# Transposing the softmax maxima in the bank of the values' products, and issuing the K, V and logit projections in smaller groups

## What was changed

The transpose of the maxima no longer goes to `ps_misc` but to the bank of the values' products, `ps_pv`. It waits there for the copy of the output of an older head (`s_oT`) in place of `free_misc`, and the first product with the values waits for its eviction (`s_mT`). The tile `mb` grows from 32 to 128 columns, of which the last 96 are zero, and the transpose takes all 128. The projection V of a unit is done and evicted by half units, at places -10 and at -7 and -6, instead of whole at -7. K is done in four steps at -2, -1, 1 and 2 instead of two steps of two at -1 and 1. The logits are done and evicted by half units at two successive places, for all but the last three units. Semaphore counts follow.

```diff
     mx = sb("mx", [P, 2, 16])
-    mb = sb("mb", [P, 2, 2, 16], BF16)
+    mb = sb("mb", [P, 2, P], BF16)
     mT = sb("mT", [32, 2, P], BF16)
...
     ps_pv = lent_ps("ps_pv", [P, SEQ])
-    misc_b = ps_misc[:, :].bitcast(BF16)
+    pv_b = ps_pv[:, :].bitcast(BF16)
...
+    def logits_at(c, do):
+
+        place = places_of(c)["logits"]
+        if c < NU - 3:
+            return {place: [lambda: do(0)], place + 1: [lambda: do(1)]}
+        return {place: [lambda: do(0), lambda: do(1)]}
+
     def between_halves(place):
...
-            def v_out():
-                act.wait_ge(s_proj, 4 * a + 1)
+            def v_out(t):
+                act.wait_ge(s_proj, 5 * a - 1 + t)
                 if a >= 6:
                     act.wait_ge(s_vs, 8 * (a // 2 - 2))
-                at = 2 * (a % 6)
-                act.activation(v_all[:, at:at + 2], ps_misc[:, 0:UT].rearrange("p (t f) -> p t f", t=2),
-                               ACT.Copy, scale=gate[:, 3:4]).then_inc(s_v, 1)
+                act.activation(v_all[:, 2 * (a % 6) + t], ps_misc[:, 0:P], ACT.Copy, scale=gate[:, 3:4]).then_inc(s_v, 1)
             def k_out():
-                act.wait_ge(s_proj, 4 * a + 2)
+                act.wait_ge(s_proj, 5 * a + 1)
                 if a > 0:
             def q_out(j):
-                act.wait_ge(s_proj, 4 * a + (4, 3)[j])
+                act.wait_ge(s_proj, 5 * a + (3, 2)[j])
                 act.activation(qf[:, 2 * j:2 * j + 2], ps_misc[:, :].rearrange("p (q t) -> p q t", q=2),
...
-            return {-12: [lambda: xnT_out(0)], -11: [lambda: xnT_out(1)], -7: [v_out], 1: [k_out], 7: [lambda: q_out(1)],
+            return {-12: [lambda: xnT_out(0)], -11: [lambda: xnT_out(1)], -10: [lambda: v_out(0)],
+                    -6: [lambda: v_out(1)], 2: [k_out], 7: [lambda: q_out(1)],
                     7.5: [lambda: exp_q(1)], 8.5: [lambda: below(1)], 12: [lambda: relu_q(1)], 15: [lambda: q_out(0)],
...
-            def exp_logits():
-                act.wait_ge(s_lg, c + 1)
-                act.activation(rt[:, 0], ps_misc[:, 0:2 * E].rearrange("p (t e) -> p t e", t=2), ACT.Exp,
-                               scale=-1.0).then_inc(s_el, 1)
+            def exp_logits(t):
+                act.wait_ge(s_lg, 2 * c + (t + 1 if c < NU - 3 else 2))
+                act.activation(rt[:, 0, t], ps_misc[:, t * E:(t + 1) * E], ACT.Exp, scale=-1.0).then_inc(s_el, 1)
             at = places_of(c)
-            return {at["T"][0]: [lambda: xn2T_out(0)], at["T"][1]: [lambda: xn2T_out(1)], at["logits"]: [exp_logits]}
+            return {at["T"][0]: [lambda: xn2T_out(0)], at["T"][1]: [lambda: xn2T_out(1)]} | logits_at(c, exp_logits)
...
                     act.wait_ge(s_mrow[(k + 1) % 4], 16 * MROWS * times)
-                act.activation(mT[:, (k + 1) % 2], misc_b[0:32, 0:P], ACT.Copy).then_inc(s_mT, 1)
+                act.activation(mT[:, (k + 1) % 2], pv_b[0:32, 0:P], ACT.Copy).then_inc(s_mT, 1)
...
                         at(8 * k + p)
-                        if p == 2 and runs(g, 1, NG + 1):
+                        if p == (3 if alone(g) else 2) and runs(g, 1, NG + 1):
                             mT_out(g, k)
...
                 relu_of(1, j)
-            for task in unit2[-7]:
-                task()
+            for p in (-10, -6):
+                for task in unit2[p]:
+                    task()
             for a in range(2):
...
         def constants_of():
-            gated(s_cst, 4)
+            gated(s_cst, 5)
             gated(s_const, 16 * 5)
...
                     dve.wait_ge(s_mTp, g - 2)
-                dve.tensor_reduce(mb[:, j, 0], mx[:, j].unsqueeze(2), AX_X, ALU.max, negate=True).then_inc(s_mh, 1)
+                high, low = mb[:, j, 0:16], mb[:, j, 16:32]
+                dve.tensor_reduce(high, mx[:, j].unsqueeze(2), AX_X, ALU.max, negate=True).then_inc(s_mh, 1)
                 dve.wait_ge(s_mh, g)
-                dve.scalar_tensor_tensor(mb[:, j, 1], mx[:, j], -1.0, mb[:, j, 0], ALU.mult, ALU.subtract).then_inc(s_mb, 1)
+                dve.scalar_tensor_tensor(low, mx[:, j], -1.0, high, ALU.mult, ALU.subtract).then_inc(s_mb, 1)
...
             dve.memset(ones[:], 1.0).then_inc(s_cst, 1)
+            dve.memset(mb[:], 0.0).then_inc(s_cst, 1)
             dve.memset(cnt[:], 0.0).then_inc(s_cst, 1)
...
-            def a_v():
-                free_misc()
-                if a == 0:
-                    pe.wait_ge(s_w, 16 * 5)
-                pe.wait_ge(s_xnT, 2 * a + 2)
-                for t in range(2):
-                    for i in range(DC):
-                        mm = pe.matmul(ps_misc[:, t * P:(t + 1) * P], xnT[:, i, t * P:(t + 1) * P],
-                                       w_sb[:, i, D + P:D + 2 * P], start=(i == 0), stop=(i == DC - 1))
-                mm.then_inc(s_proj, 1)
-                set_free(s_v, a + 1)
+            def a_v(t, steps):
+
+                if steps[0] == 0:
+                    free_misc()
+                    pe.wait_ge(s_xnT, 2 * a + t + 1)
+                for i in steps:
+                    mm = pe.matmul(ps_misc[:, 0:P], xnT[:, i, t * P:(t + 1) * P], w_sb[:, i, D + P:D + 2 * P],
+                                   start=(i == 0), stop=(i == DC - 1))
+                if steps[-1] == DC - 1:
+                    mm.then_inc(s_proj, 1)
+                    set_free(s_v, 2 * a - 1 + t)
...
-            def a_k(part):
-
-                if part == 0:
+            def a_k(i):
+
+                if i == 0:
                     free_misc()
-                    if isinstance(a, int) and a == 0:
-                        pe.wait_ge(s_w, 16 * 5)
                     pe.wait_ge(s_xnT, 2 * a + 2)
-                for i in (0, 1) if part == 0 else (2, 3):
-                    mm = pe.matmul(ps_misc[:, 0:UT], w_sb[:, i, D:D + P], xnT[:, i], start=(i == 0), stop=(i == DC - 1))
-                if part == 1:
+                mm = pe.matmul(ps_misc[:, 0:UT], w_sb[:, i, D:D + P], xnT[:, i], start=(i == 0), stop=(i == DC - 1))
+                if i == DC - 1:
                     mm.then_inc(s_proj, 1)
...
-            return {-12: [lambda: a_T(0)], -11: [lambda: a_T(1)], -7: [a_v], -1: [lambda: a_k(0)], 1: [lambda: a_k(1)],
+            return {-12: [lambda: a_T(0)], -11: [lambda: a_T(1)], -10: [lambda: a_v(0, (0, 1, 2, 3))],
+                    -7: [lambda: a_v(1, (0, 1))], -6: [lambda: a_v(1, (2, 3))],
+                    -2: [lambda: a_k(0)], -1: [lambda: a_k(1)], 1: [lambda: a_k(2)], 2: [lambda: a_k(3)],
                     5: [lambda: a_q(1, 0)], 6: [lambda: a_q(1, 1)], 7: [lambda: a_q(1, 2)],
...
-            def c_logits():
-                if isinstance(c, int) and c == 0:
+            def c_logits(t):
+                if c == 0 and t == 0:
                     pe.wait_ge(s_eb, 48)
-                free_misc()
-                pe.wait_ge(s_xn2T, 2 * c + 2)
-                for t in range(2):
-                    for i in range(DC):
-                        mm = pe.matmul(ps_misc[:, t * E:(t + 1) * E], xn2T[:, i, t * P:(t + 1) * P], rw_sb[:, i],
-                                       start=(i == 0), stop=(i == DC - 1))
+                if t == 0 or c < NU - 3:
+                    free_misc()
+                pe.wait_ge(s_xn2T, 2 * c + t + 1)
+                for i in range(DC):
+                    mm = pe.matmul(ps_misc[:, t * E:(t + 1) * E], xn2T[:, i, t * P:(t + 1) * P], rw_sb[:, i],
+                                   start=(i == 0), stop=(i == DC - 1))
                 mm.then_inc(s_lg, 1)
-                set_free(s_el, c + 1)
+                set_free(s_el, 2 * c + t + 1)
...
             at = places_of(c)
-            return {at["T"][0]: [lambda: c_T(0)], at["T"][1]: [lambda: c_T(1)], at["logits"]: [c_logits],
-                    between_halves(at["rank"]) if c < NU - 3 else at["rank"]: [c_rank]}
+            return {at["T"][0]: [lambda: c_T(0)], at["T"][1]: [lambda: c_T(1)],
+                    between_halves(at["rank"]) if c < NU - 3 else at["rank"]: [c_rank]} | logits_at(c, c_logits)
...
                         pe.wait_ge(s_oT, g - 2)
+                    pe.wait_ge(s_mT, min(g, NG))
                     pe.wait_ge(s_vs, g - 1)
             def max_T(g, k):
-                free_misc()
+
+                if g >= 3:
+                    pe.wait_ge(s_oT, g - 2)
                 pe.wait_ge(s_mb, g)
-                pe.transpose(misc_b[0:32, 0:P], mb[:, (k + 1) % 2].rearrange("p a n -> p (a n)"), identb[:]).then_inc(s_mTp, 1)
-                set_free(s_mT, g)
+                pe.transpose(pv_b[:, 0:P], mb[:, (k + 1) % 2], identb[:]).then_inc(s_mTp, 1)
...
                         at(8 * k + p)
-                        if p == 2 and runs(g, 1, NG + 1):
+                        if p == (3 if alone(g) else 2) and runs(g, 1, NG + 1):
                             max_T(g, k)
...
             set_free(s_xnT, 1)
-            pe.wait_ge(s_cst, 6)
-            for a, at in ((2, (-12, -11)), (0, (23, 28, 29)), (2, (-7, -1))):
+            pe.wait_ge(s_cst, 7)
```

(9 more changed lines are left out.)

## The program it belongs to

```python
x = x + attn(layernorm(x))        # x: 8 x 512 x 512, float32
x = x + moe(layernorm(x))

def attn(x):                      # D_MODEL 512, N_QUERY 4, N_HEAD 8, D_HEAD 16, D_KV 128
    q, k, v = x @ Wq.T, x @ Wk.T, x @ Wv.T
    scores = einsum('bsqhd,bthd->bqhst', q, k) / sqrt(16)
    a_dot = einsum('bqhst,bthd->bsqhd', softmax(scores), v)
    sigma_q = elu(q)
    a_mem = sigma_q @ memory / (sigma_q @ memory_norm)
    w = sigmoid(memory_weight)
    return a_dot * (1 - w) + a_mem * w

def moe(x):                       # 4096 tokens, 16 experts of width 192, top 4, and a shared one
    scores = sigmoid(x @ router_w.T)
    idx = top_k(scores + e_bias, 4)
    ...
```

## Baseline

| | |
|---|---|
| runs | 1868.16, 1880.38, 1884.12 us |
| median | 1880.38 us |
| the profiled execution | 1878.89 us, span 1877.1 us |
| TensorE busy | 1784.7 us, 95% |
| VectorE busy | 1145.0 us, 61% |
| ScalarE busy | 880.2 us, 47% |
| GpSimd busy | 924.6 us, 49% |

### Its profile

The page is one execution under the profiler, slowest core; times in us unless marked ns, Lnnn a source line. Parts: engine busy times, 40 slices in busy tenths (PEclk is TensorE's granted clock), DMA queues, the critical chain, the costliest instruction groups (busy, mean ns, idle before and its releaser), DMA issues. The chain is left out here.

```text
span 1877.1 us, 35163 instructions
## 1 busy us (share of the span) xinstructions
PE 1784.7 (95%) x8536; PEld 901.2 (48%) x8537; DVE 1145.0 (61%) x2171; ACT 880.2 (47%) x1726; POOL 924.6 (49%) x1127
## 2 busy tenths in 40 slices
PE   6799999999999999999999889899999999999995
PEld 5444454444454444544433345455555555555542
DVE  5567778787878787787788726433343333343433
ACT  2257766776676767667776642122211222211210
POOL 3424546676676667666555356033333333333341
PEclk9799999999999999999999989999999999999998
DMA  5422325344344534453345279898898888898889
GB/s 192 117 75 54 87 81 154 93 115 139 103 119 124 156 99 107 129 143 85 105 136 168 99 236 352 255 198 154 160 168 161 157 159 158 161 167 159 163 178 254
DMA packets 255899, 277.76 MB, mean 148 GB/s; under 512 B 57889, under 2 KB 184097, under 8 KB 253025
## 3 DMA queue, kind: packets, MB, share of 16 engines
q0 software_dynamic: 40880, 106.96, 27.1%
q1 hardware_dynamic: 151600, 127.10, 25.3%
q10 hardware_dynamic: 63296, 42.24, 8.3%
HBM read 145.65 MB, written 135.74 MB: 150 GB/s over the span
## 5 line engine op out<-in xcount | busy, mean ns | idle before, releaser
L995 DVE TENSOR_REDUCE mx<-ps_max 128x2 f32<-128x1024 f32 x512 | 618.3, 1220 | 175.3 <-PE ps_max L1205 160.5
L734 ACT ACTIVATE prob<-ps_exp 128x512 f32<-128x512 f32 x992 | 567.5, 598 | 147.9 <-PE ps_exp L1219 129.9
L1977 PE MATMUL ps_gu<-wts_sb,xT 128*128 x1152 | 399.4, 490 | 1.3 <-issue 1.3
L1219 PE MATMUL ps_exp<-qs,ks 98*128 98x512 bf16 x992 | 379.2, 383 | 19.0 <-ACT prob L734 16.6
L1205 PE MATMUL ps_max<-ks,qs 96*128 96x512 bf16 x1024 | 309.5, 384 | 10.7 <-DMA ks<-qk_parts 6.1
L1728 ACT ACTIVATE gs<-ps_gu 128x192 f32<-128x192 f32 x176 | 58.4, 332 | 520.1 <-PE ps_gu L1977 258.4
L1977 PEld LDWEIGHTS ps_gu<-wts_sb,xT 128*128 128x128 f32 x1152 | 209.7, 190 | 161.6 <-issue 46.5
L1676 POOL DMA_INDIRECT out<-yt,idx x72 | 111.7, 1551 | 355.5 <-ACT yt L1738 272.7
L1247 PE MATMUL ps_pv<-prob,vs 128*32 128x512 f32 x2048 | 252.8, 607 | 2.9 <-issue 2.9
L1219 PEld LDWEIGHTS ps_exp<-qs,ks 98*128 98x128 bf16 x992 | 96.7, 97 | 195.2 <-ACT prob L734 82.4
L1886 DVE SCALAR_TENSOR_TENSOR hid<-ps_gu,wsel,gs 128x192 f32<-128x192 f32 (+2 forms) x216 | 68.4, 345 | 173.4 <-ACT gs L1728 133.1
(11 more groups left out here) (196 smaller groups left out, 1997.6 us busy)
## 6 DMA issues: line engine op xcount, KB each, us to landing
xt<-rows_by_expert SPq DMA_DIRECT2D x296, 64.0 KB
dnr_sb<-in_dnr SPq DMA_DIRECT2D x144, 128.0 KB
xt<-rows_by_expert ACTq DMA_DIRECT2D x280, 64.0 KB
qk_parts<-parts POOLq DMA_DIRECT2D x112, 120.0 KB, 3.7
qs<-qk_parts SPq DMA_DIRECT2D x64, 192.0 KB, 3.1
wts_sb<-in_wts ACTq DMA_DIRECT2D x12, 1024.0 KB, 8.2
x_sb<-in_x SPq DMA_DIRECT2D x16, 512.0 KB
qs<-qk_parts SPq DMA_DIRECT2D x64, 128.0 KB, 3.2
```

The lines of the kernel that those rows point to most:

```text
L734: act.activation(prob[:, s, q], ps_exp[:, q % 2], ACT.Exp, scale=SCALE).then_inc(s_exp, 1)
L995: dve.tensor_reduce(mx[:, k % 2, 4 * s + 2 * p:4 * s + 2 * p + 2], ps_max[:, p], AX_X, ALU.max).then_inc(s_maxd, 1)
L1219: pe.matmul(ps_exp[:, q % 2], ks[0:ROWS + MROWS, kk, s * P:(s + 1) * P], qs[0:ROWS + MROWS, kk, q], start=True, stop=True).then_inc(s_sc, 1)
L1977: mm = pe.matmul(ps_gu[:, i, 0:2 * I], xT[:, i, d], w, start=(d == 0), stop=(d == DC - 1))
```

## Measured

New time over old: 0.9857, so faster.

| | before | after |
|---|---|---|
| median | 1881.71 us (4 runs, 1868.16 to 1884.12) | 1851.88 us (4 runs, 1850.78 to 1852.56) |
| profiled span | 1877.1 us | 1849.4 us |
| TensorE busy | 1784.7 us | 1765.4 us |
| VectorE busy | 1145.0 us | 1144.6 us |
| ScalarE busy | 880.2 us | 883.9 us |

The ratio is 0.9857 (95% interval 0.9817 to 0.9898): the kernel is 1.4% faster. The forecast was 1869 us with a range from 1850 to 1884 us, so the time lies in the range, 1.9 us from its edge, and the gain is about two and a half times the forecast one. A gain of more than 1% had been given a chance of 0.26, and a time within 1% of before 0.66.

The account below looks back on a forecast made before the run. In attention it took the tensor engine to set the pace, visibly idle only 11.1 us from 200 to 900 us. 1880.4 - 9.6 - 4 + 3 + 1 = 1870.8 us, said as 1869 us, range 1850 to 1884 us.

Parts of the forecast that it names:

- That the padding saves 9.6 us by itself: Attention: padding the transpose of the maxima to 128 columns saves 0.15 us per head, 64 times, 9.6 us.
- That the narrow shape costs time on the way in and out: Transpose of the maxima: part of its extra 0.25 us of tensor time is the price of entering and leaving 32 columns.
- Spreading, 4 us: Attention: V, K and logits in shorter groups starve the exponentials less, saving a quarter of some 16 us of waits, 4 us.
- The transpose's wait for the shared bank, 0 us: Transpose of the maxima: its 4.3 us in ten waits for the key copy are mostly hidden, so removal gains 0 us.
- New waits for the exponentials, 3 us back: Attention: more tensor speed turns partly into new waits for the exponentials, whose engine is near its limit: 3 us lost.
- Ahead of the loop, 1 us lost: Ahead of the loop: one more round trip and the longer clear cost about 1 us.
- The way to slower: Output transposes in three of four heads: 48 waits of 0.43 us behind shared-bank evictions, 21 us, giving 1890 us.

## Afterwards

### Why the prediction was right in direction and too small

The prediction summed 9.6 us saved by padding the transpose of the maxima from 32 to 128 columns, 4 us from spreading V, K and logits over more places, 3 us given back as new waits for the exponentials, and 1 us lost ahead of the loop: 1870.8 us, said as 1869 us because the fastest run before was lower. The kernel took 1851.9 us, 1.4% less than before. The range reached down to 1850 us and so just held the time, but the sum behind it was right in its direction only.

**The main cause.** In the attention part every engine walks through the same places, eight for a head and 32 for a turn of four heads, and in some of them TensorE sets the pace, in others ScalarE. A place with nothing else holds two exponentials, 1.2 us of ScalarE, against four score products, 0.88 us of TensorE, and TensorE waits; a place with a burst of 1.8 us leaves ScalarE idle. The change moves work of TensorE from the bursts to places in which ScalarE sets the pace, some of them directly ahead of the transpose of the maxima, and only with a group directly ahead of it does the cheaper transpose pay. With V alone put back in one group the changed kernel took 1868.0 us, with only the padding taken back 1861.6 us, with the logits whole 1857.0 us, with K in two steps 1853.7 us; the changed kernel itself took 1851.9 us and, run again, 1855.2 us. V is worth 0.69 us a turn: 0.40 us for its first half in a place where TensorE had waited, 0.19 us for its last steps right ahead of a transpose, and 0.11 us for the shorter burst. A steady turn went from 64.77 to 63.65 us, which is 13.5 us between the third and the 54th transpose, about half of the gain. Most of the other half lies ahead of the loop and has another cause (below).

**That the padding saves 9.6 us by itself: the step that failed.** It took tensor time between starts for time on the path, and it read one transpose for all 64. The next score product needs the bank of an earlier exponential: in the kernel before it started 0.16 us behind the first transpose of a turn but 0.52 and 0.26 us behind the second and third. With the padding and the new bank, and V, K and logits as before, the product ahead of a transpose started 0.22 us and no longer 0.31 us before it, but the product behind it came later, 0.20 us and more after the transpose, so that the stretch from the one product to the other was at most 0.05 us shorter than before, at all four; the kernel took 1876.2 us at a ratio of 0.9991 (0.9963 to 1.0018), no gain. In the changed kernel the same padding is worth 6.5 to 9.7 us. That this comes near 9.6 us is luck: it is 0.2 us at three of four transposes and nothing at the one with no group ahead of it, where the prediction had 0.15 us at each, and it is there only through another part of the change, which the prediction had not joined to it.

**That the narrow shape costs time on the way in and out: right.** A product of 32 columns started 0.31 us behind a score product, one of 128 columns 0.22 us; where ScalarE was not behind, the next product followed after 0.16 and 0.06 us. It is 0.19 us per transpose, where the prediction had 0.15 us.

**Spreading, 4 us: undersized.** It had been priced as a quarter of the listed waits, 11.1 us in 700. V alone is worth 13 to 16 us of the time, and 0.69 us of each turn. Half of a V stands where 0.81 us went by between two score products with nothing in between. Of those the list of waits has 0.43 us, and of the 0.20 us behind a transpose it has nothing, so the list is no bound to what spreading can win.

**The transpose's wait for the shared bank, 0 us: wrong for the change as a whole.** By itself the new bank does nothing in the steady part (64.76 us a turn with it alone). But without it the other moves cost more than they win: with the transpose put back in the shared bank, the changed kernel took 1888.2 us, 33 to 36 us more, and a steady turn 65.46 us. In the list TensorE waited 31 times in 700 us, 13.6 us, for the copies of V, K and logits that now end at the transpose's place.

**New waits for the exponentials, 3 us back: right in kind, wrong in size.** With the padding and the new bank alone they took back all that the padding saved, though the list grew only from 11.1 to 12.2 us. With V, K and logits spread as well, the listed ones fell to 6.9 us.

**Ahead of the loop, 1 us lost: the wrong sign, and the clock is most of it.** The third transpose started at 102.77 and 102.19 us in two profiles of the changed kernel, and at 112.75 and 109.74 us in two of the kernel before, 8.8 us of gain in the mean. The first product of scores for the maxima started at 55.5 and 56.7 us and no longer at 58.4 and 57.8 us, 2.0 us in the mean; ahead of it TensorE waited for the keys' parts. From there to the third transpose TensorE was at the lower of its two clock levels for 23.0 and 15.9 us in the kernel before, and for 6.6 and 3.4 us in the changed one (summed from the granted clock of short stretches). Over the fourteen profiles of this case this part took 44.1 us and 0.45 us more for each us at the lower level, to within 1.5 us. By that estimate the lower level makes 6.5 of the 8.8 us, and with the earlier start it is nearly all.

What keeps the clock up is not settled. The kernel before was at the lower level from about 78 to 84 us, right behind a transpose that had waited 0.95 us in the shared bank, and from about 102 to 108 us, behind 2.9 us without work; the changed kernel had 2.7 us without work at the same point and was low for 3.4 us behind it in one profile and not at all in the other. With V whole the changed kernel was at the lower level for 15.7 us and with the shared bank for 23.5 us, and their third transposes started at 106.67 and 109.67 us; all its other variants had 6.8 to 10.0 us. The earlier first product goes with V, K and logits and not with the transpose: 57.5 to 58.5 us in all profiles with V, K and logits as before, 55.2 to 56.7 us in all others; none of the single parts taken back undid it.

The accounts close. In the mean of the two profiles of each, 1875.7 against 1852.2 us, the gain is 23.5 us: 8.8 ahead of the third transpose, 13.4 to the 54th and 1.4 behind it, to rounding.

**The way to slower did not come.** It had 48 output transposes wait 0.43 us each for an eviction one place ahead of them. Between 200 and 900 us TensorE waited for nothing but exponentials, 6.9 us in the list: the score products of the next place stand between the eviction's group and the output's transpose.

### What to carry to other kernels

Where two engines share a software pipeline, look at each place for the one that sets its pace: work taken off TensorE counts only in the places that are TensorE's, and a part of a change can be worth nothing alone and 10 us with the others. Put small pieces of independent work in the empty places and give them a buffer of their own, or the waits for it (33 to 36 us here) eat more than the filling wins. Price it from the distances between starts, not from the durations nor from the list of waits, and read them at every kind of place: one transpose of four told the wrong thing here. And look at the granted clock of each stretch before a gain there is put down to the schedule.

### What the hardware showed that was not expected

- Changing from products of 128 columns to one of 32 and back cost 0.09 us on entry (0.31 against 0.22 us) and 0.10 us on exit (0.16 against 0.06 us), so that a transpose of four times the columns was the cheaper one.
- Ahead of the loop, a profile of the kernel before was at the lower clock level for 16 to 23 us and one of the changed kernel for 3 to 7 us, and the time followed at 0.45 us for each such us.
- The kernel before spread over 20 us from run to run (1868 to 1889 us), the changed one over 6 (1850.8 to 1857.0 us). The steady part repeats to 0.3 us in two profiles of each; what varied between them lay at the two ends.
- With the transpose waiting in the shared bank, TensorE's granted clock fell for a moment four times within the steady part (near 340, 541, 739 and 937 us, three turns apart); of the other profiles only that of the kernel before with the padding alone shows this there, once. The level was low from about 335 to 338 us at the first fall; the only idle time of TensorE in the list from 330 to 347 us are the 0.28 us of a transpose's wait for the shared bank, up to 334.57 us. Each fall cost 1.7 us (a turn of 67.12 in place of 65.46 us). By windows of 7, 3 and 7 us (columns: span, busy times of PE, PEld, DVE, ACT, POOL, granted clock, DMA share, GB/s):

```profile
335.00:342.00 7.00, 7.00 (x36) 3.15 (x34) 4.99 (x8) 4.04 (x8) 5.07 (x4) 0.76 0.02 5
342.00:345.00 3.00, 3.00 (x16) 2.07 (x15) 2.42 (x8) 1.30 (x3) 0.00 (x0) 1.00 0.00 0
345.00:352.00 7.00, 6.76 (x42) 2.56 (x40) 5.59 (x12) 5.46 (x11) 3.73 (x5) 1.00 0.30 71
```

  0.76 is the mean of a stretch at 1.2 and one at 2.4 GHz. What ended the higher level there stays open.
